# The first two gate and up units of a block of experts move ahead, into the PSUM banks of the attention scores

**Profiler page.** How to read it: one execution, slowest core, us unless ns; L and a number is a source line. 1 busy time by engine, 2 the same in 40 slices (tenths; PEclk the granted TensorE clock), 3 DMA queues, 4 the chain that set the end, 5 groups by cost and what they waited for, 6 DMA issues and landing times.

```text
span 237.0 us, 3575 instructions; the slowest of 8 cores (229.9 to 237.0 us)
## 1 busy us (share of the span) xinstructions
PE 198.4 (84%) x1233; PEld 125.7 (53%) x1233; DVE 160.9 (68%) x357; ACT 94.9 (40%) x179; POOL 116.5 (49%) x202
## 2 busy tenths in 40 slices
PE   6597166999999886986887978898866999999994
PEld 6454112434579775852322333333422399999992
DVE  3274899999699965052677778778795156893870
ACT  2035401000020017224536878678765646333320
POOL 1223299697599994022016566566556337460000
PEclk9679655999999998578897999999995599999999
DMA  5300000000000000020480531011101240003301
GB/s 108 95 0 0 1 0 3 0 1 0 0 0 3 0 0 0 3 89 3 140 179 14 170 120 47 9 38 46 44 6 42 63 120 0 0 3 86 95 1 44
DMA packets 10994, 9.32 MB, mean 39 GB/s; under 512 B 1328, under 2 KB 9408, under 8 KB 10976
## 3 DMA queue, kind: packets, MB, share of 16 engines
q1 hardware_dynamic: 10688, 8.69, 13.6%
q10 hardware_dynamic: 288, 0.39, 0.7%
HBM read 7.82 MB, written 1.26 MB: 38 GB/s over the span
## 4 chain that ended last, share of the span: by engine, by line
PE 44%; DVE 41%; issue 5%; ACT 4%; DMA 3%; POOL 1%; DVEq 0%; ACTq 0%; POOLq 0%
DVE negm L1118 11%; PE psum L1589 5%; DVE sh L1040 4%; DVE sprod L1038 4%; PE psum L1343 3%; PE psum L1524 3%; PE psum L1484 3%; PE psum L1553 3%; DMA wmod_sb<-wmod 3%; PE psum L1555 3%; PE psum L1554 3%; PE psum L1303 3%; DVE tb L1021 2%; DVE lm L1012 2%; PE psum L1509 2%
## 5 line engine op out<-in xcount | busy, mean ns | idle before, releaser
L1118 DVE TENSOR_REDUCE negm<-psum 128x1 f32<-128x512 f32 x64 | 41.4, 686 | 12.3 <-PE psum L1484 10.4
L839 ACT ACTIVATE ex<-psum 128x1024 f32<-128x1024 f32 x32 | 32.4, 1022 | 9.1 <-PE psum L1509 9.0
L1553 PE MATMUL psum<-h_hi,w_hi 128*128 128x256 f32 x72 | 26.0, 361 | 0.0
L1221 DVE TENSOR_TENSOR hid<-psum,ex 128x256 f32<-128x256 f32 x36 | 14.6, 421 | 15.2 <-ACT ex L877 14.9
L1484 PE MATMUL psum<-ks,qs 64*128 64x512 bf16 x64 | 22.9, 396 | 1.4 <-DVE negm L1118 0.5
L1524 PE MATMUL psum<-ex,v_ext 128*32 128x256 f32 x256 | 23.0, 435 | 0.2
L877 ACT ACTIVATE ex<-psum 128x256 f32<-128x256 f32 x36 | 13.7, 383 | 21.3 <-PE psum L1555 21.3
L1589 PE MATMUL psum<-hid,w_down 128*128 128x256 f32 x72 | 20.3, 380 | 0.0
L1555 PE MATMUL psum<-h_lo,w_hi 128*128 128x256 f32 x72 | 20.3, 282 | 0.0
L1554 PE MATMUL psum<-h_hi,w_lo 128*128 128x256 f32 x72 | 20.3, 282 | 0.0
L1336 PE MATMUL psum<-amp,ident 128*128 128x512 f32 x16 | 11.5, 872 | 9.5 <-POOL amp L621 9.5
(11 more groups left out here) (248 smaller groups left out, 404.8 us busy)
## 6 DMA issues: line engine op xcount, KB each, us to landing
w_raw<-w_experts SPq DMA_DIRECT2D x9, 256.0 KB, 2.7
w_down<-w_experts SPq DMA_DIRECT2D x1, 1152.0 KB, 7.7
cb_first<-combine_rows SPq DMA_DIRECT2D x8, 128.0 KB, 3.2
ex<-combine_rows SPq DMA_DIRECT2D x8, 128.0 KB, 3.3
score_rows<-parts SPq DMA_DIRECT2D x2, 240.0 KB, 2.5
qs<-score_rows SPq DMA_DIRECT2D x2, 240.0 KB, 4.1
ks<-score_rows SPq DMA_DIRECT2D x2, 240.0 KB, 5.8
wmod_sb<-wmod ACTq DMA_DIRECT2D x1, 384.0 KB, 6.7
```

The costliest lines, as they stand in the source:

```text
L839: act.activation(ex[:, n % NX], psum[:, 3 + 2 * (n % 2):5 + 2 * (n % 2), :], ACT.Exp, scale=SCALE).then_inc(s_ex, 1)
L1118: dve.tensor_reduce(negm[:, w % 2, i // 2, i % 2:i % 2 + 1], ring_bank(u), AX, ALU.max, negate=True).then_inc(s_rel_dve, 1)
L1553: pe.matmul(dst, w_hi[:, e, columns], rhs_hi, start=start, stop=False, skip_group_check=True)
```

**Old kernel.**

| what | value |
|---|---|
| median of 3 executions | 236.94 us (235.94 to 237.14) |
| the profiled execution's own time | 238.7 us |
| span of its slowest core (core 3) | 237.0 us |
| spans of the 8 cores | 229.9 to 237.0 us |
| mean granted TensorE clock of the cores | 0.892 to 0.931 of full speed |
| busy on core 3: PE, DVE, ACT, POOL | 84%, 68%, 40%, 49% of the span |

**Computes.**

```python
def _L0_ffn_ref(X, norm1_w, norm2_w, wq, wk, wv, wo, router_w, sh_gate, sh_up, sh_down, e_gate, e_up, e_down):
    B, S, d = X.shape                        # S = 512, d = 128, 16 heads of 8
    h = rmsnorm(X, norm1_w)
    q, k, v = ...                            # h @ wq, h @ wk, h @ wv, by head
    scores = jnp.einsum('bshd,bthd->bhst', q, k) * scale
    attn = jax.nn.softmax(scores, axis=-1)
    ctx = jnp.einsum('bhst,bthd->bshd', attn, v).reshape(B, S, d)
    X = X + ctx @ wo
    h2 = rmsnorm(X, norm2_w).reshape(B * S, d)
    combine = ...                            # softmax of h2 @ router_w, the two best of 8 experts
    shared = swiglu(h2, sh_gate, sh_up, sh_down)
    gate = jnp.einsum('td,edf->etf', h2, e_gate)
    up = jnp.einsum('td,edf->etf', h2, e_up)
    eout = jnp.einsum('etf,efd->etd', jax.nn.silu(gate) * up, e_down)
    spec = jnp.einsum('etd,te->td', eout, combine)
    return X + (shared + spec).reshape(B, S, d)
```

**Change tried.** With `EARLY = 2`, units 0 and 1 of half 0 become steps of the attention's last window (`w == NW + 1`): unit 0 directly behind the first shifted scores of the last turn, unit 1 behind the second values step of the turn before it. They write ring banks instead of banks 3 and 4. Their SiLU and product (`early_silu`) stand behind the copy of the last weighted values, where the SiLU of unit 0 stood. Units 2 to 5 now carry the wait for the exponentials. Counts of the ring's semaphore skip the early units, through `nth_of`.

```diff
+    EARLY = 2
...
                 if w < NW:
                     steps.append(("scores", w, i))
+                if w == NW + 1 and 0 < i <= EARLY:
+                    steps.append(("early_gate_up", i - 1, 0))
...
-            steps += [("gate_up", 0, 0), ("values", last, 1), ("weighted", len(groups) - 1, 0), ("silu", 0, 0), ("gate_up", 1, 0), ("silu", 1, 0)]
+            steps += [("values", last, 1), ("weighted", len(groups) - 1, 0), ("early_silu", 0, 0), ("early_silu", 1, 0)]
...
-                   "combine_rows": (s_rel_dve, "combine_out"), "block_out": (s_rel_dve, "block_out")}
+                   "combine_rows": (s_rel_dve, "combine_out"), "early_gate_up": (s_rel_dve, "early_silu"), "block_out": (s_rel_dve, "block_out")}
...
+        nth_of = {u: sum(v[0] != "early_gate_up" for v in ring[:i + 1]) for i, u in enumerate(ring)}
...
-            def silu(u):
+            def silu(u, src):
                 act.wait_ge(s_gu, u + 1)
-                act.activation(sl[:, u % NGU, :], bank(3 + u % NGU)[:, 0:HT], ACT.Silu).then_inc(s_sl, 1)
+                act.activation(sl[:, u % NGU, :], src[:, 0:HT], ACT.Silu).then_inc(s_sl, 1)
...
+                elif kind == "early_silu":
+                    product(a, ring_bank(("early_gate_up", a, 0)))
+                    dve.wait_ge(s_prod, a + 1)
+                    dve.sem_inc(s_rel_dve, 1)
...
-            def gate_up(u):
+            def gate_up(u, dst):
...
                 if u >= NGU:
 
                     pe.wait_ge(s_prod, u - NGU + 1)
-                else:
-
-                    pe.wait_ge(s_ex, 2 * NW - 1 + u // 2)
-                dst = bank(3 + u % NGU)
+                if EARLY <= u < EARLY + NGU:
+
+                    pe.wait_ge(s_ex, 2 * NW - 1 + u % NGU // 2)
...
+                elif kind == "early_gate_up":
+                    gate_up(a, take(u))
```

More of the change, by code:

```diff
@@ L668, in split_maxima @@
                 if w >= 2:
-                    pool.wait_ge(s_ring, place_of[("maxima", w - 2, 0)] + 1)
+                    pool.wait_ge(s_ring, nth_of[("maxima", w - 2, 0)])
                 hi, mid, lo = (mpad[:, w % 2].rearrange("p t (g c) -> p t g c", g=2)[:, :, :, ROWS + i] for i in range(MROWS))
@@ L816, in placed_q @@
                 u = ("place_q", p, 0)
-                act.wait_ge(s_ring, place_of[u] + 1)
+                act.wait_ge(s_ring, nth_of[u])
                 act.activation(qs[:, p, :], ring_bank(u), ACT.Copy).then_inc(s_rel_act, 1)
@@ L846, in weighted @@
                 if g >= 2:
-                    act.wait_ge(s_ring, place_of[("context", g - 2, 0)] + 1)
+                    act.wait_ge(s_ring, nth_of[("context", g - 2, 0)])
                 act.activation(ct[:, g % 2, :], bank(7)[:, 0:HT], ACT.Copy).then_inc(s_ct, 1)
@@ L903, in _ @@
                     act.activation(r1[:, 5, :], r1[:, 4, :], ACT.Tanh, scale=0.5).then_inc(s_de, 1)
+                elif kind == "early_silu":
+                    silu(a, ring_bank(("early_gate_up", a, 0)))
                 elif kind == "silu":
-                    silu(a)
+                    silu(a, bank(3 + a % NGU))
                 elif kind == "down_out":
@@ L1107, in _ @@
             u = ("place_k", 0, 0)
-            dve.wait_ge(s_ring, place_of[u] + 1)
+            dve.wait_ge(s_ring, nth_of[u])
             dve.tensor_scalar(ks[head(1), 0, :], ring_bank(u)[head(1)], ones_rows[head(1), 0:1], None, ALU.add).then_inc(s_k0, 1)
@@ L1213, in combine_out, with product @@
                 dve.sem_inc(s_cmT, 1)
-            def product(u):
+            def product(u, src):
                 dve.wait_ge(s_sl, u + 1)
@@ L1220, in product @@
                     dve.wait_ge(s_dn, u - NH + 1)
-                dve.tensor_tensor(hid[:, u % NH, :], bank(3 + u % NGU)[:, HT:2 * HT], sl[:, u % NGU, :], ALU.mult).then_inc(s_prod, 1)
+                dve.tensor_tensor(hid[:, u % NH, :], src[:, HT:2 * HT], sl[:, u % NGU, :], ALU.mult).then_inc(s_prod, 1)
             def weigh(u):
@@ L1268, in _ @@
                     combine_out(a)
+                elif kind == "early_silu":
+                    product(a, ring_bank(("early_gate_up", a, 0)))
+                    dve.wait_ge(s_prod, a + 1)
+                    dve.sem_inc(s_rel_dve, 1)
                 elif kind == "silu":
-                    product(a)
+                    product(a, bank(3 + a % NGU))
                 elif kind == "weigh" and a >= NM:
@@ L1621, in _ @@
                     pe.transpose(take(u)[0:TPH * E, 0:P], comb[:, :, :].rearrange("p t e -> p (t e)"), ident[:, :]).then_inc(s_ring, 1)
+                elif kind == "early_gate_up":
+                    gate_up(a, take(u))
                 elif kind == "gate_up":
-                    gate_up(a)
+                    gate_up(a, bank(3 + a % NGU))
                 elif kind == "down":
```

**Estimate beforehand.** TensorE, busy without a break, was taken as the bound. New waits losing 0.8 to 1.2 us, against up to some 1.0 us returned by the clock, made a likeliest loss of 0.6 us: 237.5 us, range 235.8 to 239.0.

**Outcome.** The edit cost 1.1% of the run time.

| what | before | after |
|---|---|---|
| median of 4 executions | 237.04 us (235.94 to 238.59) | 240.31 us (239.91 to 241.16) |
| ratio after / before, 95% interval | | 1.0107 (1.0064 to 1.0151) |
| the profiled execution's own time | 238.7 us | 239.9 us |
| span of its slowest core | 237.0 us (core 3) | 238.2 us (core 3) |
| spans of the 8 cores | 229.9 to 237.0 us | 233.5 to 238.2 us |

The kernel became slower, by 2.5 us worked out from the ratio (1.5 to 3.6); the two medians lie 3.27 us apart, inside that interval.

The account below looks back on a forecast made before the run.

Parts of the forecast that it names:

- no hole here for the two units to fill: From 182 us on the slowest core, TensorE is busy throughout the stretch shown, so time changes only through new waits and clock.
- wait 0.2 to 0.6 us for the exponential: Behind the last scores, one values step of about 0.6 to 1.0 us covers the 1.02 us exponential: 0.2 to 0.6 us stall.
- about 0.6 us for table load and copy: Other values step (0.64 us) and unit 2 (0.7 us) against load, dummy activation and copy (about 1.9 us): about 0.6 us stall.
- The lower figure: The 0.2 us end of the predicted TensorE stall for the last exponential, behind the last scores.
- three products, not two: VectorE has three products instead of two ahead of the context, from about the same start; no size given.
- 0.8 to 1.2 us are lost in sum: Total predicted loss from new waits around the last exponential and context, before any return from the clock.
- bring the full clock back as soon as they start: Early dense units restore full clock 2.5 us earlier; some 1.0 us returns, and gain and loss cancel.
- the likeliest case: Between the waits' full loss and cancellation by the clock: a loss of 0.6 us, giving 237.5 us.
- a credit that did not come: Time expected back from an earlier full clock at the dense units: some 1.0 us if it returned as they start.
- hardly gives the loss back: TensorE, busy to the end, hardly recovers the 0.8 to 1.2 us lost in new waits.
- the stated range: The forecast's range for the whole changed kernel: 235.8 to 239.0 us, around 237.5 us.

**Why the prediction was wrong.**

The main cause of the slowdown is three new waits of TensorE. By running two dense units ahead of the last shifted scores, the change starts the last exponential 2.33 us later (7.57 instead of 5.24 us after the last maxima matmul, the last step that both kernels share ahead of the change), and those two units were the work that had covered what follows it. TensorE then waits 0.62 us for the exponential and 0.60 us for table load and copy. A third wait, 0.44 us ahead of the transposes, is for VectorE. Together they are 1.66 us of the 1.68 us by which the stretch from that matmul to the end of the program grew, from 54.84 to 56.52 us. With the last scores put back ahead of the two units, and the context put ahead of one product on VectorE, the stretch took 54.71 us. With the last scores late in the kernel before, no unit moved into another bank, it took 56.87 us.

Point by point, as the prediction had it:

- That TensorE has no hole here for the two units to fill: right. It was busy for the whole stretch before; its work stayed the same, and even with every new wait removed the kernel was no faster than before within its interval (ratio 0.9974, 0.9933 to 1.0016).
- That it would wait 0.2 to 0.6 us for the exponential and about 0.6 us for table load and copy: right in kind, and at the upper end in size: 0.62 and 0.60 us. The lower figure had the covering values step at half clock; by then the clock was full, and the step covered only 0.57 us.
- That VectorE would have three products, not two, ahead of the context: misread, it had three before too. No price was put on it, yet VectorE's way to the context cost 0.44 us. What made it slow is mainly the change's own code: to give a ring bank back, VectorE waits for the end of each early unit's product before it goes on, and the three products took 1.57 us. In the kernel before with only the last scores late, behind a copy just as late, they took 1.08 us, and the transposes lost 0.07 us instead of 0.44. With the context moved ahead of one product the 0.44 us fell by 0.34 us.
- That 0.8 to 1.2 us are lost in sum: too little, it was 1.66 us; the missing term is VectorE's.
- That the dense units might bring the full clock back as soon as they start, 2.5 us earlier and worth about 1.0 us, so that the likeliest case lies between, at a loss of 0.6 us: this is the step that failed. The granted clock went from 1.2 to 2.4 GHz 6.55 us after the last maxima matmul before and 6.35 us after, means of the 8 cores, while the first unit began 2.56 us earlier. The clock came back 0.20 us earlier, worth some 0.1 us by an estimate from these two figures. About half of the loss was written off against a credit that did not come.
- That TensorE, busy to the end, hardly gives the loss back: right, from the transposes to the end it took 43.65 us before and 43.68 us after.

The sum without the clock's credit and with the third wait would have been 236.94 + 1.7 = 238.6 us, which lies inside the stated range. The measured 240.31 us lies 1.7 us above that and outside the range, and no trace shows where those 1.7 us are. The interval of the ratio, 1.5 to 3.6 us, holds the 1.68 us, near its lower end. In the profiled executions the last maxima matmul, ahead of which both kernels have the same steps, falls at 175.5 to 181.9 us by core before and at 176.8 to 181.4 us after (means 178.3 and 178.7), and at means of 178.5 to 179.7 us in the six other kernels, with no order by what was changed in them. The kernel before itself took 235.94 to 238.59 us in the four executions that the change is compared with, and had medians of 238.84 and 238.77 us on the chips of the experiments. So its 237.04 us here may have been low, by chance or by the chip; that is not shown, and no run shows that the change takes time elsewhere.

**What to carry to other kernels.**

Before filling a place with work pulled forward, look at what the pulled work was covering where it stood: on an engine that works in order, dense work is also the cover of the latencies on other engines behind the step ahead of it. The head of the longest chain (here the last scores, then exponential, table load, copy, context) goes first, and the free work behind it; the same two units cost 1.68 us ahead of the last scores and 0.28 us behind them. Look also at how a moved step gives its buffer back: two waits of VectorE for its own products stretched three products from 1.08 to 1.57 us, just ahead of the context that TensorE was waiting for. And inside a stretch in which an engine is busy without a break, reordering its own work can gain only by the clock; do not put down a return of the clock as income before a run shows it.

**What the runs showed of the hardware.**

The return of the clock did not follow the dense matmuls. In four kernels the first dense unit began 3.54 to 3.58 us after the last maxima matmul, and the granted clock rose to 2.4 GHz at 6.35 to 6.68 us, means over the cores; in four others it began at 5.05 to 6.10 us, and the clock rose at 6.50 to 6.82 us. Single cores lie between 5.5 and 7.3 us. In all of them TensorE had worked almost without a break from that matmul on (at most 0.11 us idle), at first mostly on matmuls with 32 columns or 64 rows of weights. What the return goes by, these runs do not tell.

Exponential and Tanh share a table here: with Tanh in place of SiLU no load appears behind the last exponential. The Trainium skill says so too (ScalarE: Activation LUTs, section "Table sets: the hidden batching unit"), and this trace agrees: the copy then ended 1.15 us after the exponential, against 1.78 us with the load (9.90 less 8.75, and 10.38 less 8.60 us after the last maxima matmul). The same page, section "What ACT_TABLE_LOAD costs", gives about 1.28 us for the load and about 1.38 us more for a drain at each switch. The load took 1.28 us here, but no drain of that kind shows: the dummy activation began 0.01 us after the load's end (191.54 against 190.25 + 1.28), and the load 0.03 us after the exponential's end. By the page's total the copy would have come some 1.4 us later still, an estimate that the measured row overrules.
